# Two adjacency layers on eight cores: own units of the last block moved to its start, weight buffers handed out by when they come free

### What is the reference?

```python
def reference(x, adj, item_feat, W_item, b_item, W_user, b_user, W, B):
    h = item_feat @ W_item.T + b_item                    # 10000 x 128
    x1 = layernorm(x + relu(adj @ h + x @ W_user.T + b_user))
    msg = x1 @ W + B
    sens = exp(-(1/adj - 1) ** 2 / (2 * 0.5 * 0.5))
    weights = where(adj < 1, sens, 0)                    # 10000 x 10000
    return layernorm(x1 + weights @ msg)
```

### What was edited?

Own units stand at other places. In block 1 they follow stream positions 6 (an early one), 9, 13, 17, 21, 25, 29, 33, 38; in block 7 positions 5, 10, 15, 19, 23, 27, 31, 35 (and 13 as before); in block 8 positions 1, 3, 5, 7, 8, 9, 10, 11. The number of units and of each kind is unchanged. The last own unit becomes x = 409 (416 before).

Reread masks start at x = 410 and come every second unit, the last at 426 and 427. The three `weights` buffers and the `over` buffers are one pool: each use takes the one that comes free first, counted in units, and the planner asserts two units of distance. Applies of direct tiles come one to a unit: tiles 56 to 59 at 403, 404, 405, 407 (chunk 14's messages are made at 402), tiles 60 to 63 at 411, 412, 413, 415; applies of the first four own tiles stand at 421 to 424, the fifth at 427, the other five own ones at 428, tiles 64 to 68 at 429. The own norm stands at fixed distances from the last own unit, so it moves with it: sums 412, turn 413, statistics 416, rstd and product 417, messages 420. The last block's product follows its turn at 427, and its message stands at 428.

```diff
         for b in range(1, last):
-            own_unit(b, 13, (early if b in (1, 3, 5) else again).pop(0))
+            own_unit(b, 6 if b == 1 else 13, (early if b in (1, 3, 5) else again).pop(0))
...
-        slots = [(b, pos) for b in range(1, last) for pos in (5, 10, 15, 20, 25, 30, 35, 40)][1:]
-        slots += [(last, pos) for pos in range(2, 19, 2)]
+        slots = [(1, pos) for pos in (9, 13, 17, 21, 25, 29, 33, 38)]
+        slots += [(b, pos) for b in range(2, last - 1) for pos in (5, 10, 15, 20, 25, 30, 35, 40)]
+        slots += [(last - 1, pos) for pos in (5, 10, 15, 19, 23, 27, 31, 35)]
+        slots += [(last, pos) for pos in (1, 3, 5, 7, 8, 9, 10, 11)]
...
-                stages = dict(sums=end_x, add=end_x, turn=end_x, stats=end_x + 1, product=end_x + 1, rstd0=end_x + 1,
-                              rstd=end_x + 1, message=end_x + 2)
+                stages = dict(sums=end_x, add=end_x, turn=end_x, stats=end_x + 1, product=end_x, rstd0=end_x + 1,
+                              rstd=end_x + 1, message=end_x + 1)
...
+        apply_at, at = {}, 0
+        for t in range(self.FIRST_LAST):
+            apply_at[t] = at = max(self.unit_of_own[t] + 6, message_at[t] + 1, at + 1)
+        own_from = done + 12
+        order = self.own_tiles + list(range(self.FIRST_LAST, self.FIRST_OWN))
+        for i, t in enumerate(order):
+            apply_at[t] = own_from + i if i < 4 else end_x if i == 4 else end_x + 1 if i < len(self.own_tiles) else end_x + 2
...
-        late = [self.unit_at[last, pos] for pos in (19, 20, 22, 24, 26, 28)] + [end_x - 1, end_x, end_x + 1, end_x + 2]
+        late = [done + 1 + 2 * i for i in range(len(self.REREAD) - 1)] + [end_x]
...
-            if x >= end_x - 1:
-                offsets = dict(w_mask=0, w_log=0, w_invert=1, w_act_square=2, w_dve_square=1, w_exp=3)
+            if x >= end_x - 2:
+                offsets = dict(w_mask=0, w_log=1, w_invert=2, w_act_square=2, w_dve_square=2, w_exp=3)
...
+        free = [(-9, ("turn", i, 0), None) for i in range(WEIGHT_BUFFERS)]
+        free += [(self.done_with[first + over - 1], ("over", first, half), None)
+                 for first in range(0, self.TILES - over + 1, over) for half in range(2)]
+        for u, (kind, t, x) in enumerate(self.uses):
+            needed = x - (4 if kind == "reread" else 0)
+            turns = [f for f in free if f[1][0] == "turn"]
+            best = min(turns if min(turns)[0] + 3 <= needed else free, key=lambda f: (f[0], f[1]))
+            assert best[0] + 2 <= needed, (u, kind, t, x, best)
+            free.remove(best)
+            self.place.append(best[1])
+            self.held_by.append(best[2])
+            free.append((x + 9 if kind == "early" else apply_at[t], best[1], u))
...
         def wait_weights_free(eng, u):
-            kind, turn, _ = pl.place[u]
-            if kind == "over":
-                eng.wait_ge(multiplied, pl.done_with[turn + pl.over - 1] + 1)
-            elif turn >= WBUFS:
-                kind, t, _ = pl.uses[in_turn[turn - WBUFS]]
-                if kind == "early":
-                    eng.wait_ge(weights_stored[turn % WBUFS], stores_to(turn % WBUFS, turn) * 16)
+            kind, slot, _ = pl.place[u]
+            held_by = pl.held_by[u]
+            if held_by is not None:
+                held_as, t, _ = pl.uses[held_by]
+                if held_as == "early":
+                    eng.wait_ge(weights_stored[slot], stores_to(slot, u) * 16)
                 else:
                     eng.wait_ge(applied, apply_of[t] + 1)
+            elif kind == "over":
+                eng.wait_ge(multiplied, pl.done_with[slot + pl.over - 1] + 1)
```

More of the change, by code:

```diff
@@ L126, in place_stages @@
         done = self.last_own_unit
-        self.uses = [("early" if t in self.STORED else "direct", t, x) for t, x in
-                     sorted(self.unit_of_own.items(), key=lambda tx: tx[1]) if t not in self.REREAD]
-        late = [self.unit_at[last, pos] for pos in (19, 20, 22, 24, 26, 28)] + [end_x - 1, end_x, end_x + 1, end_x + 2]
[L130 to L141, removed]
-            if x >= end_x - 1:
-                offsets = dict(w_mask=0, w_log=0, w_invert=1, w_act_square=2, w_dve_square=1, w_exp=3)
[L144 to L153, removed]
-        self.over = over
         message_at = {}
@@ L180, in place_stages @@
         put("own_x_load", self.block_end[last - 1] + 8, 0)
-        for kind, t, x in self.uses:
-            if kind == "direct":
-                put("apply", max(x + 6, message_at[t] + 1), t)
-        for i, t in enumerate(self.own_tiles + list(range(self.FIRST_LAST, self.FIRST_OWN))):
-            put("apply", end_x - 1 + (i > 0) + (i > 3) + (i > 6) + 4 * (i > 9), t)
+        apply_at, at = {}, 0
+        for t in range(self.FIRST_LAST):
+            apply_at[t] = at = max(self.unit_of_own[t] + 6, message_at[t] + 1, at + 1)
@@ L188, in place_stages @@
+        own_from = done + 12
+        assert at < own_from < end_x - 2
+        order = self.own_tiles + list(range(self.FIRST_LAST, self.FIRST_OWN))
+        for i, t in enumerate(order):
+            apply_at[t] = own_from + i if i < 4 else end_x if i == 4 else end_x + 1 if i < len(self.own_tiles) else end_x + 2
+        for t in sorted(apply_at, key=lambda t: (apply_at[t], t in order and order.index(t))):
+            put("apply", apply_at[t], t)
         self.applied_in = [t for x in range(end_x + 7) for t in self.at.get(("apply", x), [])]
@@ L189, in place_stages @@
         assert len(self.applied_in) == self.TILES
+        self.uses = [("early" if t in self.STORED else "direct", t, x) for t, x in
+                     sorted(self.unit_of_own.items(), key=lambda tx: tx[1]) if t not in self.REREAD]
+        late = [done + 1 + 2 * i for i in range(len(self.REREAD) - 1)] + [end_x]
+        assert late[-2] < end_x
+        self.uses += [("reread", t, x) for t, x in zip(self.REREAD, late)]
+        for u, (kind, _, x) in enumerate(self.uses):
+            offsets = dict(w_mask=0, w_log=2, w_invert=3, w_act_square=4, w_dve_square=3, w_exp=5)
+            if x >= end_x - 2:
+                offsets = dict(w_mask=0, w_log=1, w_invert=2, w_act_square=2, w_dve_square=2, w_exp=3)
+            for stage, d in offsets.items():
+                put(stage, x + d, u)
+            if kind == "reread":
+                put("w_reload", x - 5, u)
@@ new lines, in place_stages @@
+        self.act_squares = [kind != "reread" and u % 2 == 1 for u, (kind, _, _) in enumerate(self.uses)]
+        self.done_with = {}
+        for x in range(self.block_start[last], end_x):
+            for t in self.units[x][1]:
+                self.done_with[t] = x
+        self.over = over = self.OWN * 4 // (self.D * 4) + 1
+        free = [(-9, ("turn", i, 0), None) for i in range(WEIGHT_BUFFERS)]
+        free += [(self.done_with[first + over - 1], ("over", first, half), None)
+                 for first in range(0, self.TILES - over + 1, over) for half in range(2)]
@@ L254, in two_graph_layers @@
                                                         offset=feat_at + (place[2] * TILES + place[1]) * D * 4)
[L255 removed]
+                         for place in sorted(set(pl.place)) if place[0] == "over"}
         high = [sb(f"high{i}", [P, SLOT], F32R) for i in range(HALVES)]
```

18 lines of the change are left out of this document (9 added, 9 removed).

### What did one profiled run look like?

One profiled execution on the slowest core, in us unless ns is written; L12 is line 12 of the kernel. 1 busy time (PEld: TensorE's weight loads), 2 busy tenths in 40 slices (PEclk: granted clock), 3 DMA queues, 4 the chain that ended last, 5 costly groups with the idle time before them and its releaser, 6 DMA issues.

```text
span 1393.3 us, 14894 instructions; the slowest of 8 cores (1386.8 to 1393.3 us)
## 1 busy us (share of the span) xinstructions
PE 1328.7 (95%) x5920; PEld 1047.7 (75%) x5920; DVE 1147.8 (82%) x994; ACT 1067.0 (77%) x782; POOL 23.3 (2%) x49
## 2 busy tenths in 40 slices
PE   6889999999999999999999999999999999999866
PEld 5668777777777787777777777777777777888734
DVE  4778879888988898889888998889788978887943
ACT  3656769788777888887788888887888878878742
POOL 1000000000000000000000000000000000000000
PEclk9999999999999999999999999999999999999979
DMA  8999999999999999999999999999999999999500
GB/s 251 328 311 331 322 336 332 328 325 337 333 328 312 339 332 325 340 328 342 323 313 333 336 324 337 328 337 333 308 307 333 336 331 323 322 313 310 178 0 19
DMA packets 68869, 425.87 MB, mean 306 GB/s; under 512 B 7918, under 2 KB 9808, under 8 KB 28864
## 3 DMA queue, kind: packets, MB, share of 16 engines
q1 hardware_dynamic: 63440, 406.07, 87.8%
q0 software_dynamic: 4784, 18.66, 4.5%
q10 hardware_dynamic: 576, 0.20, 0.1%
HBM read 421.05 MB, written 3.84 MB: 305 GB/s over the span
## 4 chain that ended last, share of the span: by engine, by line
PE 82%; DMA 8%; DVE 5%; ACT 3%; issue 2%; SPq 0%; DVEq 0%; ACTq 0%
PE stream L873 19%; PE stream L864 19%; PE stream L868 19%; PE second_own L908 10%; DMA raw<-adj 8%; PE first_own L873 2%; PE first_own L864 2%; DVE low L812 2%; PE first_own L868 2%; PE both_own L908 2%; ACT high L649 2%; PE stream L887 1%; PE spare L931 1%; PE both_own L873 1%; PE both_own L868 1%
## 5 line engine op out<-in xcount | busy, mean ns | idle before, releaser
L812 DVE TENSOR_TENSOR low<-raw,high 128x2048 fp32r<-128x2048 f32 (+2 forms) x427 | 884.3, 2083 | 193.0 <-ACT high L649 192.1
L649 ACT ACTIVATE high<-raw 128x2048 fp32r<-128x2048 f32 (+2 forms) x427 | 743.7, 1745 | 248.0 <-PE stream L873 160.6
L864 PE MATMUL stream<-high,feat_high 128*128 128x512 f32 (+4 forms) x1422 | 387.5, 395 | 21.7 <-ACT high L649 16.7
L873 PE MATMUL stream<-low,feat_high 128*128 128x512 f32 (+4 forms) x1422 | 371.1, 384 | 9.8 <-DVE low L812 9.6
L868 PE MATMUL stream<-high,feat_low 128*128 128x512 f32 (+4 forms) x1422 | 369.3, 383 | 0.0
L864 PEld LDWEIGHTS stream<-high,feat_high 128*128 128x128 f32 (+2 forms) x1422 | 257.5, 189 | 75.2 <-ACT high L649 23.7
L873 PEld LDWEIGHTS stream<-low,feat_high 128*128 128x128 f32 (+2 forms) x1422 | 261.1, 189 | 66.5 <-DVE low L812 16.4
L868 PEld LDWEIGHTS stream<-high,feat_low 128*128 128x128 f32 (+2 forms) x1422 | 261.9, 189 | 51.9
L908 PE MATMUL second_own<-weights,msg 128*128 128x512 f32 x256 | 120.8, 594 | 0.0
L807 DVE SCALAR_TENSOR_TENSOR weights<-raw 128x1250 f32<-128x1250 f32 x69 | 100.3, 1454 | 0.0
L642 ACT ACTIVATE weights<-weights 128x1250 f32<-128x1250 f32 x69 | 85.2, 1234 | 0.6 <-DVE weights L807 0.5
(11 more groups left out here) (129 smaller groups left out, 638.3 us busy)
## 6 DMA issues: line engine op xcount, KB each, us to landing
raw<-adj SPq DMA_DIRECT2D x312, 1024.0 KB, 10.7
raw<-adj SPq DMA_DIRECT2D x78, 625.0 KB, 9.9
raw<-adj SPq DMA_DIRECT2D x25, 837.0 KB, 8.7
over<-adj POOLq DMA_DIRECT2D x9, 625.0 KB, 10.2
x_blk<-x_t POOLq DMA_DIRECT2D x8, 512.0 KB, 10.7
early_weights<-weights POOLq DMA_DIRECT2D x5, 625.0 KB, 9.9
raw<-early_weights SPq DMA_DIRECT2D x5, 625.0 KB, 4.9
y<-item_t POOLq DMA_DIRECT2D x10, 256.0 KB, 8.6
```

The lines of the kernel that those rows point to most:

```text
L649: nc.scalar.activation(high[x % HALVES][0:rows, 0:cols], raw[x % RAW][0:rows, 0:cols], ACT.Copy).then_inc(high_ready, 1)
L812: nc.vector.tensor_tensor(low[x % RAW][0:rows, 0:cols], raw[x % RAW][0:rows, 0:cols], f32(high[x % HALVES][0:rows, 0:cols]), ALU.subtract) ...
L864: nc.tensor.matmul(acc, feat_high[0:TILE[t], t, :], move_high[0:TILE[t], i * wide_all + at:i * wide_all + at + wide], start=starts and i = ...
L873: last = nc.tensor.matmul(acc, feat_high[0:TILE[t], t, :], move_low[0:TILE[t], i * wide_all + at:i * wide_all + at + wide], start=False, s ...
```

### What were the times without the change?

| | us |
|---|---|
| median of 3 runs | 1394.78 (1393.4 to 1412.92) |
| the profiled execution | 1395.21 |
| its span on the slowest core (core 1) | 1393.3 |
| spans of the eight cores | 1386.8 to 1393.3 |
| TensorE busy | 1328.7 (95%) |
| VectorE busy | 1147.8 (82%) |
| ScalarE busy | 1067.0 (77%) |
| last unit multiplied at | 1326.0 |

### Did it help?

New time over old: 0.9889, so faster.

| | before | after |
|---|---|---|
| median | 1394.32 us | 1378.62 us |
| profiled execution's span, slowest core | 1393.3 | 1376.6 |
| spans of the eight cores | 1386.8 to 1393.3 | 1368.2 to 1376.6 |
| median over the cores: end of block 0 to end of block 7 | 1017.3 | 1027.4 |
| block 8 | 128.9 | 130.2 |

The ratio is 0.9889, with a 95% interval of 0.9877 to 0.9900: 1.1% faster, 15.7 us, where 18.4 were forecast. The interval doesn't reach 1, so the gain is clear of the noise, though small. The last three lines of the table are read from each core's timeline: a block's end is the start of ScalarE's sums out of PSUM for it, less than 0.1 us behind TensorE's last matmul. I use the same three lengths for the experiments.

The account below looks back on a forecast made before the run. TensorE bounds the kernel to about 1285 us, then VectorE makes it wait, and a chain follows the last unit. Gains 13.2 + 4.7 + 0.5 = 18.4 us off 1395.2 give 1376.8, median 1376; forecast 1371 to 1382, range 1366 to 1387.

Parts of the forecast that it names:

- Its own signs: Behind the last unit no wait over 1 us, clock near 1.00, 38 us; last unit's end near 1336; landings under 14.
- Steps 1 and 2: Behind the last unit: two TensorE waits, 13.2 us, and the slow clock after them, 4.7 us, both go.
- Step 2: Behind the last unit: applies after the two waits run at the lower clock; 2.8 and 1.9 us, sum 4.7, go.
- Step 3: Eleven applies stay behind the last unit, four and own sums go ahead: no gain; last weights 6 us in hand.
- Step 4: Block 8, units 413 to 421: VectorE's crowded work makes `low` late and TensorE idle, taken as 6.0 us.
- rival A: Block 8: VectorE's knot dissolves, no idle or slow clock left; 9.5 us more gain, 1367; chance 0.16.
- Step 5: Dense start of block 8: at unit 398 VectorE's `low` comes 2.1 us late.
- Step 6: Stream of block 8: idle 8.1 us and slow clock 1.4, 9.5 against 10.05 before: a gain of 0.5 us.
- Step 7: Block 8: ten reloads from stage 405 on land hidden under TensorE, with little to spare: zero.
- Rival D: Block 8: late reloads hold up masks and `low`; gain gone from 19 us landings, near 1423 from 22; chance 0.04.
- Step 8: Buffers and block 1 with its early own unit: nobody waits for buffers; zero, between -2 and +2 us.

Follow-up runs that it names:

- weights_first: The kernel before with short due times from three units ahead of the end instead of one; 1389.10 us, ratio 0.9955.
- applies_behind: The changed kernel with the applies of tiles 69 to 72 put back behind the last unit; 1380.50 us, ratio 0.9888.
- product_late: The changed kernel with the last block's product back behind five applies and its message one stage later; 1379.44 us, ratio 0.9882.
- act_squares: The changed kernel with six of ten reread squares moved from VectorE to ScalarE; 1377.01 us, ratio 0.9867.
- norm_late: The changed kernel with four applies back behind the last unit and the own norm's second part five units later; 1382.70 us, ratio 0.9916.
- own_between: The changed kernel with the last own units of blocks 1 and 7 moved to position 40, between blocks; 1379.88 us, ratio 0.9887.
- reload_late: The changed kernel with each reload held until the fifth unit ahead of its mask is multiplied; 1379.27 us, ratio 0.9893.
- old_blocks: The changed kernel with blocks 1 to 7 as before the change and nine own units in block 8; 1374.60 us, ratio 0.9855.

### Why the prediction came out as it did

**Time.** 1376 was forecast, 1378.62 measured, in the forecast's own range (1371 to 1382). By stretch:

| | forecast | measured |
|---|---|---|
| tail | 67.3 to 38 | 66.5 to 38.3 |
| block 8, from its start to the last unit (forecast: 128.9 and the 10 us by which the last unit moves to 1336, less 7.7) | about 131 | 129.4 to 130.2 |
| blocks 1 to 7 above moved work | 0 | +2.4 to +3.2 |

**Its own signs, one by one.** Behind the last unit no wait is over 1 us (the longest is 0.54), and the tail has its 38 us. The clock there is 1.00 only up to the end of the last apply. The last unit ends at 1338.1 on the slowest core, for 1336. TensorE waits 4.2 us for `low` at 398, 417 and 420, for 8. The landings of `over` reach 15.0 us (15.4 the second time), for under 14, and none is late. Blocks 1 to 7 lie 2.4 us above the moved work, and 3.2 the second time, about the 3 us from which the prediction would have called itself wrong.

**Steps 1 and 2 (the tail's waits and its clock) were right**, and nearly so in size. 17.9 us of waits and slow clock, 8.4 us of applies and some 2.5 of own sums moved ahead make 28.8; the tail lost 28.2. Step 2 counted one slow apply behind the second wait, 1.9 us, but the next was slow too (kernel before):

```profile
1355.51 2.26 PE L908 MATMUL second_own<-raw,msg 128*128 128x512 f32 x4
...
1357.99 1.88 PE L908 MATMUL second_own<-raw,msg 128*128 128x512 f32 x4
```

From 1351.21 to 1357.99 two applies took 6.8 us, 2.6 more than 4.2, so the parts make 29.5 and the near agreement is partly luck. weights_first shows the 9.00 us to be a matter of order on ScalarE.

**Step 3 (eleven behind, four ahead, no gain by itself) was right**, by applies_behind, and the product's place is worth nothing, by product_late. The last weights had 5.6 us in hand for 6.

**Step 4 (the knot on VectorE) had the right place and the right delay, and took all of it for waiting.** "I take 6.0": 1.95 + 0.32 + 0.36 = 2.6 us of waits were measured at units 417, 420 and 421. On the slowest core `low` of 413 ended at 1281.6 and TensorE began unit 414 at 1288.33, so VectorE's lead was 6.7 us, 0.8 more than step 4 has. But VectorE then took 32.6 us to the end of `low` of 420, 0.8 more than the 31.8 listed, and the two cancel. TensorE began its matmuls with that `low` at 1314.26, 25.9 us after the start of 414, where step 4 wants it at 21.4: 4.5 us late, as its sum says. Of these only 2.3 are idle. Another 1.6 passed in slow matmuls: from 1302.12 to the start of unit 418 at 1306.85 TensorE took 4.7 us, and 3.1 for the same work in `act_squares`. The last 0.6 I can't assign. While TensorE is slow VectorE catches up, as it does while TensorE waits. So the term was too large by the 1.5 that I had added for unevenness, and by the part of the delay that was slow clock and no wait. The knot did not dissolve, which is rival A. The kernel before shows the same exchange: core 1 waits 1.68 and 4.37 us at its knot and core 4 1.67 and 2.80, with the clock low between the two, and block 8 takes 128.99 and 128.87 us. That the knot is a matter of place and not of VectorE's sum is shown by norm_late.

**Step 5 (unit 398) was right in place and size**: 2.1 forecast, 1.93 measured.

**Step 6 (stream idle and clock) came out by two errors that cancel.** Idle 8.1 forecast, 5.4 measured. The slow clock was 1.4 forecast; measured are 1.6 us behind 417, where it fell on all eight cores, and 1.5 behind 398, on the four where it fell. With 0.4 at the block's first unit that is 7.4 or 8.9 us in all for 9.5. The clock was argued from two waits, 1.68 us with no fall behind it and 3.36 us with one. The first holds for core 1 alone. On the seven other cores of the same execution the wait at that place was 1.66 to 1.68 us and the clock fell within 1.6 us of its end, as here on core 4:

```profile
1310.28 1.25 PE L873 MATMUL stream<-low,feat_high 128*128 128x384 f32 x6 [1.67 <-DVE low L812]
```

```profile
1312.00:1314.00 2.00, 2.00 (x10) 2.00 (x9) 2.00 (x8) 1.93 (x2) 0.00 (x0) 0.50 0.73 190
```

The trace that the prediction had in hand showed this; reading one core for the clock was the error.

**Missed in step 6: the wait at the first unit of a block.** TensorE may not start block 8 before ScalarE has taken the sums of block 7. Before, an own unit and an apply stood between the blocks; the change moved them away in block 7 and block 1, and 0.87 us of wait appear at each. own_between, where the own units are back and these waits are gone, shows the cause, and also that its removal alone gains nothing.

**Step 7 (reloads hidden) was right** with more to spare than I had written, by reload_late. Rival D and the rule behind it (the Trainium skill, SBUF — State Buffer, section "SBUF: two separate sides": a load issued by GpSimd waits for its descriptors while VectorE holds the shared port) cost nothing here: the longest landing is 14.8 us on the slowest core, VectorE waits for none, and spread out they take 6.5 to 8.2 us with VectorE as busy as before (83%). Whether the rule adds something to each landing no run here shows.

**Step 8 (blocks 1 to 7, "zero, between -2 and +2") failed.** It cost 2.4 to 3.2 us, and old_blocks, which takes it back, is 4 to 5 us faster than the change. The step weighed VectorE's extra 2.8 us against 0.8 and 1.2 and then called it zero. It left out VectorE's lack of slack from 209 to 228 us, where it was busy 18.8 of 19 us in the kernel before, and TensorE's waits for `low` there grew (on core 4 from 0.56 + 0.28 + 0.93 to 0.55 + 1.83 us). And it looked at block 1 only, while block 2 lost 1.6 us.

### What carries over to other kernels?

Read the stretch behind the last load as a chain by itself, and ask of each wait whether it is an amount of work or an order: here two waits and the clock behind them made 18 of 67 us, and a change of order removed them. When work is moved out of such a stretch, give each engine's in-order list a place where the engine that sets the pace has work of its own; the same norm cost 2.6 us of waiting at unit 417 and 5.4 us at 422. And where only the end gains, leave the steady part as it was: thinning out the last block cost 4 to 5 us of the 20 that the rest of the change gains, most of it in blocks 1 and 2. Look at every core before reading a rule from one: the length of a wait didn't tell whether the clock would fall.

### What did the runs show of the hardware that I had not expected?

A wait of under 2 us can bring TensorE's clock down to its lower level (1.2 GHz), and the same wait doesn't always. At unit 398 the slowest core (core 4) and core 1 of the same execution both waited 1.93 us. Granted clock (the eighth figure, behind POOL's) around it, first core 4, then core 1:

```profile
1230.00:1232.00 2.00, 1.34 (x6) 1.20 (x7) 2.00 (x2) 2.00 (x3) 0.00 (x0) 0.78 0.79 286
1232.00:1234.00 2.00, 2.00 (x10) 2.00 (x10) 2.00 (x2) 2.00 (x2) 0.00 (x0) 0.50 0.42 72
```

```profile
1228.00:1230.00 2.00, 1.90 (x14) 1.81 (x15) 2.00 (x3) 2.00 (x2) 0.00 (x0) 1.00 0.82 275
1230.00:1232.00 2.00, 2.00 (x17) 2.00 (x16) 1.93 (x4) 2.00 (x3) 0.00 (x0) 1.00 0.83 269
```

At unit 398 it fell on four of the eight cores, with waits of 1.91 to 1.94 us on all; at unit 417 the waits were 1.95 to 1.96 us and it fell on all eight; in the kernel before it fell behind waits of 1.66 to 1.68 us on seven. A fall cost most of the wait again: block 8 takes 130.9 us on the cores where it fell at 398 and 129.4 on the others. In the knot of the kernel before, where VectorE sets the pace, it cost nothing further: the next wait was shorter by 1.0 to 1.6 us on the seven cores than on the one where it hadn't fallen (2.80 to 3.39 for 4.37 us), and block 8 was as long. The Trainium skill (TensorE: Matmul & The Clock Gate, Part 1: The HAM clock gate) has TensorE's clock at 1.2 GHz after idling and at 2.4 GHz after busy time, and says that the moment of the change varies from run to run. The two levels agree with the 0.50 and 1.00 above. That waits of one length lower the clock on one core and not on another fits a moment that varies; no run here shows its cause.
